# Delta rule: log decays spread over partitions by a transfer, and the next weights loaded in seven parts

## The diff under test

The sums G are stored to DRAM once, a row of 512 numbers for each step. In each step the DMA queue reads the row of the next step into all 128 partitions of one half of the tile Gm. At the step's top GpSimd masks the half that was loaded one step ahead, and the exponentials read it in place of PSUM. The three matmuls of a step and their constants are gone. TensorE's transposes of Zf wait for the copy of K out of their bank, no longer for the exponentials. The weights of the next pair of heads are loaded in seven parts, one in each of steps 0 to 6.

```diff
+        Gm = sb("Gm", [P, 2, U, P])
...
+        A_g = nc.dram_tensor("dr_g", (SLOTS + 1, U * P), F32, kind="Internal").ap()
...
+                sp.wait_ge(rows_set, 4)
+                rows = A_g[0:SLOTS, :].rearrange("(q c) (b hh n) -> hh q (c b) n", c=NC, b=B, hh=2)
+                for hh in range(2):
+                    sp.dma_start(rows[hh], Grows[hh::2]).then_inc(g_stored, 16)
+                sp.wait_ge(g_stored, 48)
...
-                    last = nc.tensor.matmul(bank[4 + t // 4][0:3 * H, (t % 4) * P:(t % 4 + 1) * P],
-                                            G3[:, t, :, :].rearrange("p a h -> p (a h)"), ident[:], start=True, stop=True)
+                    last = nc.tensor.transpose(bank[4 + t // 4][0:H, (t % 4) * P:(t % 4 + 1) * P], nG[:, t, :], ident[:])
...
+                    nc.scalar.activation(Grows[:, 4 * n:4 * n + 4, :].rearrange("p t n -> p (t n)"), bank[4 + n][0:H, :],
+                                         ACT.Copy, scale=-1.0).then_inc(rows_set, 1)
...
-                nc.vector.scalar_tensor_tensor(Grest[:], nG[:], -1.0, G16[:, 0], ALU.mult, ALU.subtract).then_inc(split_steps, 1)
...
+                def decays_from_memory(s, c):
+                    sp.wait_ge(exp_ready.sem, exp_ready.before(s - 1))
+                    settled()
+                    sp.wait_ge(decay_ready.sem, decay_ready.before(s))
+                    settled()
+                    sp.dma_start(Gm[:, c % 2].rearrange("p u n -> p (u n)"),
+                                 A_g[ds(s + 1, 1), :].rearrange("a n -> (a n)").partition_broadcast(P)).then_inc(decay_in.sem, 16)
...
+                def next_weights(q, par, c, s):
+                    if c < 5:
+                        sp.wait_ge(convolved.sem, convolved.after(s - 3))
+                        settled()
+                        for i in ((0, 1), (2,), (3,), (4,), (5,))[c]:
+                            load_piece(sp, q + 1, 1 - par, i)
+                    elif c == 5:
+                        sp.wait_ge(gate_projected.sem, gate_projected.after(s - 3))
+                        settled()
+                        load_gate(sp, q + 1, 1 - par)
+                    elif c == 6:
+                        sp.wait_ge(out_ready.sem, out_ready.after(s - 3))
+                        settled()
+                        load_out(sp, q + 1, 1 - par)
...
                         if more or c < NC - 1:
+                            sp.wait_ge(rhs_ready.sem, rhs_ready.after(s))
+                            settled()
+                            decays_from_memory(s + 1, c + 1)
                             am_to_memory(s, c)
...
-                        if more and c == 1:
-                            sp.wait_ge(convolved.sem, convolved.after(s - 3))
-                            settled()
-                            for i in range(6):
-                                load_piece(sp, q + 1, 1 - par, i)
...
+                        if more:
+                            next_weights(q, par, c, s)
...
+                def mask_decays(s, c):
+                    pool.wait_ge(decay_in.sem, decay_in.after(s))
+                    settled()
+                    nc.gpsimd.affine_select(out=Gm[:, c % 2], in_=Gm[:, c % 2], compare_op=ALU.is_ge, fill=NEG, base=0,
+                                            pattern=[[0, U], [1, P]], channel_multiplier=-1).then_inc(decay_ready.sem, 1)
...
                             stage_front(s)
+                            mask_decays(s, c)
                             squares(s, c)
...
-                        last = nc.scalar.activation(Ex[:, u, :], bank[7][:, u * P:(u + 1) * P], ACT.Exp,
+                        last = nc.scalar.activation(Ex[:, u, :], Gm[:, c % 2, u, :], ACT.Exp,
                                                     bias=vecF[:, 1, u:u + 1])
...
-                def sum_decays(s, c, hp):
-                    pe.wait_ge(k_copied.sem, k_copied.after(s))
-                    nc.tensor.matmul(bank[7][:], ident16[:], causal16[:], start=True, stop=False, skip_group_check=True)
-                    for hh in range(2):
-                        last = nc.tensor.matmul(bank[7][:].rearrange("p (b h n) -> p b h n", b=B, h=2)[:, :, hh, :],
-                                                Sel[:, ds(2 * hp + hh, 1), :].rearrange("p a n -> p (a n)"),
-                                                GT[:, (c + 1) % NC, :].rearrange("p (b n) -> p b n", b=B),
-                                                start=False, stop=True, skip_group_check=True)
-                    last.then_inc(decay_ready.sem, 1)
...
-                def turn_z(s, exps):
-                    pe.wait_ge(exp_ready.sem, exps)
+                def turn_z(s, copied):
+                    pe.wait_ge(k_copied.sem, copied)
...
-                            sum_decays(s, c, q + 1 if c == NC - 1 else q)
```

More of the change, by code:

```diff
@@ L251, in delta_rule @@
         vecB_all = sb("vecB_all", [P, SLOTS + 2, 3, U])
-        Sel = sb("Sel", [P, H + 2, P], BF16)
-        GT = sb("GT", [P, NC, B * P], BF16)
+        Gm = sb("Gm", [P, 2, U, P])
         QK = sb("QK", [P, RING, 2, U, P])
@@ L281, in delta_rule @@
         spread_done = sem("spread_done")
-        split_steps = sem("split_steps")
+        g_stored = sem("g_stored")
         G_turned = sem("G_turned")
-        sel_steps = sem("sel_steps")
         rows_cleared = sem("rows_cleared")
@@ L333, in delta_rule @@
             beta = sb1("beta", [P, NC * B, H])
[L334 to L337, removed]
+            Grows = sb1("Grows", [H, NC * B, P])
             n0 = BlockNorm(nc, tools, ctx1, "n0", ident, half, X, None, None, bank[6:8], depth=4)
@@ L353, in _ @@
                     load_out(sp, 0, w)
+                sp.wait_ge(rows_cleared, 1)
+                sp.dma_start(A_g[SLOTS:SLOTS + 1, :], zeros[0:1].rearrange("p u n -> p (u n)")).then_inc(g_stored, 16)
+                sp.wait_ge(rows_set, 4)
[3 more added lines that the diff above has]
+                sp.wait_ge(g_stored, 48)
             @block.gpsimd
@@ L358, in _ @@
                 nc.gpsimd.memset(zeros[:], 0.0).then_inc(zeros_set, 1)
-                nc.gpsimd.memset(GT[:], 0.0).then_inc(rows_cleared, 1)
                 n0.pool_x(pool, 0)
@@ L396, in _ @@
                 nc.tensor.matmul(bank[2][:, 0:NC * B * H], ones[:], gf, start=True, stop=True).then_inc(sums_ready, 1)
-                pe.wait_ge(split_steps, 6)
+                pe.wait_ge(G_neg, 1)
                 for t in range(NC * B):
-                    last = nc.tensor.matmul(bank[4 + t // 4][0:3 * H, (t % 4) * P:(t % 4 + 1) * P],
-                                            G3[:, t, :, :].rearrange("p a h -> p (a h)"), ident[:], start=True, stop=True)
+                    last = nc.tensor.transpose(bank[4 + t // 4][0:H, (t % 4) * P:(t % 4 + 1) * P], nG[:, t, :], ident[:])
                 last.then_inc(G_turned, 1)
@@ L431, in _ @@
                 act.wait_ge(G_turned, 1)
-                act.wait_ge(rows_cleared, 1)
                 for n in range(4):
-                    nc.scalar.activation(GT[0:3 * H, 2 * n:2 * n + 2, :].rearrange("p c n -> p (c n)"), bank[4 + n][0:3 * H, :],
-                                         ACT.Copy).then_inc(rows_set, 1)
+                    nc.scalar.activation(Grows[:, 4 * n:4 * n + 4, :].rearrange("p t n -> p (t n)"), bank[4 + n][0:H, :],
+                                         ACT.Copy, scale=-1.0).then_inc(rows_set, 1)
             @block.vector
@@ L446, in _ @@
                 n0.dve_norm_x(dve, 3)
[L447 to L452, removed]
                 dve.wait_ge(ab_ready, 1)
@@ L476, in _ @@
                 nc.vector.tensor_scalar(nG[:], running, -1.0, None, ALU.mult).then_inc(G_neg, 1)
-                dve.wait_ge(G_neg, 1)
-                nc.vector.tensor_scalar(G16[:, 0], nG[:], -1.0, None, ALU.mult).then_inc(split_steps, 1)
-                dve.wait_ge(split_steps, 1)
-                nc.vector.scalar_tensor_tensor(Grest[:], nG[:], -1.0, G16[:, 0], ALU.mult, ALU.subtract).then_inc(split_steps, 1)
[L482 to L487, removed]
                 dve.wait_ge(G_exp, 2)
@@ L504, in _ @@
                 dve.wait_ge(G_neg, 1)
-                dve.wait_ge(rows_cleared, 2)
+                dve.wait_ge(rows_cleared, 1)
                 spread(vecF_all[:, :SLOTS, 0, :], beta)
@@ L579, in delta_rule @@
         kq_ready = per_slot("kq_ready", 2, -1)
+        decay_in = per_slot("decay_in", 16, -1)
         decay_ready = per_slot("decay_ready", 1, -1)
@@ L701, in pair_of_heads @@
                             blocks_from_memory(s)
-                        if more and c == 1:
-                            sp.wait_ge(convolved.sem, convolved.after(s - 3))
-                            settled()
-                            for i in range(6):
-                                load_piece(sp, q + 1, 1 - par, i)
[L707 to L713, removed]
+                        if more:
+                            next_weights(q, par, c, s)
+                decays_from_memory(-1, -1)
```

(13 more changed lines are left out.)

## The program it belongs to

```python
beta = jax.nn.sigmoid(bb) * 2.0
g = -jnp.exp(A_log) * jax.nn.softplus(a + dt_bias)
q = _l2norm(q) * DK ** (-0.5)
k = _l2norm(k)
...
def step(S, inp):
    qt, kt, vt, gt, bt = inp
    S = S * jnp.exp(gt)[..., None, None]
    v_old = jnp.einsum('bhk,bhkv->bhv', kt, S)
    delta = (vt - v_old) * bt[..., None]
    S = S + jnp.einsum('bhk,bhv->bhkv', kt, delta)
    ot = jnp.einsum('bhk,bhkv->bhv', qt, S)
    return (S, ot)
```

## Where the time went without the edit

| what | before |
|---|---|
| time, median of 3 runs | 2755.37 us (2754.47 to 2755.71) |
| the profiled execution's own time, its span | 2762.57 us, 2760.7 us |
| busy: TensorE, VectorE, ScalarE, GpSimd | 91%, 63%, 53%, 38% |
| GT matmuls (L1177, L1179), times and median each | 65 x 389 ns, 130 x 273 ns |
| ScalarE's exponentials (L879), times and mean each, 100 to 1560 us | 256 x 370 ns |
| TensorE idle ahead of the transposes of Zf (L1244) | 32.8 us in 26 waits, ended by ScalarE's Zf |
| ScalarE idle ahead of Zf (L923), 100 to 1560 us | 21.1 us, 20.9 of it ended by GpSimd's factor f |
| GpSimd idle ahead of its first product (L762), 700 to 1000 us | 18.4 us in 12 waits for the transfer into Db |

### One profiled run, no edit

The page is one execution under the profiler, slowest core; times in us unless marked ns, Lnnn a source line. Parts: engine busy times, 40 slices in busy tenths (PEclk is TensorE's granted clock), DMA queues, the critical chain, the costliest instruction groups (busy, mean ns, idle before and its releaser), DMA issues. The chain is left out here.

```text
span 2760.7 us, 67058 instructions
## 1 busy us (share of the span) xinstructions
PE 2515.2 (91%) x21859; PEld 1791.6 (65%) x21859; DVE 1726.3 (63%) x4084; ACT 1468.3 (53%) x4198; POOL 1042.5 (38%) x3038
## 2 busy tenths in 40 slices
PE   5999999999999999999999859995888886999998
PEld 4787878888888788888788725552333333565554
DVE  5676777777777677777777535544677765454442
ACT  2677777777777777777777511110555551111111
POOL 3466666666666566666666411101000000010000
PEclk9999999999999999999999979996899998999999
DMA  2121211211212112112111030001133214232322
GB/s 72 33 53 44 52 48 42 54 48 45 54 43 52 48 41 52 48 47 52 43 41 41 24 115 1 1 0 30 33 56 54 47 28 113 44 46 29 57 44 40
DMA packets 296076, 125.39 MB, mean 45 GB/s; under 512 B 121168, under 2 KB 290640, under 8 KB 295728
## 3 DMA queue, kind: packets, MB, share of 16 engines
q1 hardware_dynamic: 295728, 121.05, 20.3%
HBM read 80.29 MB, written 23.72 MB: 38 GB/s over the span
## 5 line engine op out<-in xcount | busy, mean ns | idle before, releaser
L1016 DVE SCALAR_TENSOR_TENSOR dr_conv<-PS,dr_cw,dr_conv 128x256 f32<-128x256 f32 x1185 | 571.6, 483 | 94.0 <-ACT dr_conv L860 63.0
L1154 PE MATMUL PS<-Xc,dr_Wp 128*128 128x262 f32 x1584 | 446.9, 405 | 10.8 <-PEq L645 6.4
L1154 PEld LDWEIGHTS PS<-Xc,dr_Wp 128*128 128x128 f32 x1584 | 273.8, 193 | 49.1 <-issue 10.4
L762 POOL TENSOR_TENSOR dr_Dm<-dr_Db 32x14 f32<-32x14 f32 (+6 forms) x896 | 231.5, 258 | 139.0 <-DMA dr_Db<-dr_am 78.9
L766 POOL TENSOR_TENSOR dr_Db<-dr_Db,dr_Dm 32x14 f32<-32x14 f32 (+6 forms) x896 | 237.4, 265 | 71.0 <-POOL dr_Dm L762 0.3
L192 POOL TENSOR_TENSOR n_rstd<-n_rstd,half 128x4 f32<-128x4 f32 x16 | 16.9, 1056 | 647.1 <-DVE n_rstd L148 647.1
L860 ACT ACTIVATE dr_conv<-PS,dr_cw 128x256 f32<-128x256 f32 x395 | 189.3, 479 | 127.8 <-PE PS L1154 127.7
L2010 ACT ACTIVATE at_PT<-PS 128x512 f32<-128x512 f32 (+3 forms) x384 | 170.5, 490 | 123.7 <-PE PS L1927 101.5
L2029 DVE TENSOR_REDUCE at_mx<-PS 128x1 f32<-128x128 f32 (+7 forms) x256 | 181.1, 752 | 85.7 <-PE PS L1900 84.0
L2277 PE MATMUL PS<-XT,ex_W 128*128 128x512 f32 x512 | 230.8, 593 | 0.0
L2335 ACT ACTIVATE do_sg<-PS 128x512 f32<-128x512 f32 x80 | 47.8, 597 | 318.3 <-PE PS L2277 318.3
(11 more groups left out here) (263 smaller groups left out, 5756.3 us busy)
## 6 DMA issues: line engine op xcount, KB each, us to landing
dr_am<-dr_AM SPq DMA_DIRECT2D x64, 256.0 KB, 2.3
dr_Tm<-dr_t SPq DMA_DIRECT2D x64, 256.0 KB, 2.9
dr_Xm<-dr_x SPq DMA_DIRECT2D x64, 256.0 KB, 3.4
do_cwB<-do_cw_rows SPq DMA_DIRECT2D x64, 256.0 KB, 8.5
dr_Wp<-in_L_W_qkv SPq DMA_DIRECT2D x96, 64.0 KB, 1.9
at_qs<-at_QP SPq DMA_DIRECT2D x96, 64.0 KB
at_ks<-at_QP SPq DMA_DIRECT2D x96, 64.0 KB
ex_W<-in_w SPq DMA_DIRECT2D x16, 256.0 KB, 5.4
```

Source lines behind the costliest of these rows:

```text
L762: nc.gpsimd.tensor_tensor(prod, Db[:, 0:k, k:k + 1].broadcast_to([P // BLK * U, k, n]), Db[:, k:k + 1, k + 1:].broadcast_to([P // BLK * U, ...
L1016: ins = nc.vector.scalar_tensor_tensor(out, src[:, :, j:j + P], cw[:, w, hh, kind, j:j + 1], out, ALU.mult, ALU.add)
L1154: last = nc.tensor.matmul(bank[i % 2][:, 0:B * CW].rearrange("p (b n) -> p b n", b=B), Wp[:, w, k, kind, hh, :], Xc[:, (c + 2) % NC, k, :, ...
```

## Measured

New time over old: 1.004, so close to no change.

| what | before | after |
|---|---|---|
| median in the comparison | 2755.37 us (2754.18 to 2756.47, 5 runs) | 2769.31 us (2761.63 to 2770.91, 5 runs) |
| profiled execution's own time, its span | 2762.57 us, 2760.7 us | 2769.31 us, 2767.5 us |

The ratio is 1.004, with a 95% interval of 1.0027 to 1.0054: the change made the kernel slower, by 13.9 us between the medians.

The account below looks back on a forecast made before the run. The prediction took ScalarE's unpaused chain, not busy TensorE, to set the pace. Exponentials 5.6 us and transfers 1 us, the rest 0, gave 2755.4 + 6.6 = 2762 us; range 2749 to 2779 us in 8 of 10 cases.

Parts of the forecast that it names:

- 0.1 us a step there would be 6 us more, and I count 1 us: DMA queue: spread transfer and small weight parts, issued right behind the transfer GpSimd waits for, counted as 1 us more.
- The exponentials, "5.6 us": ScalarE's chain: exponentials reading SBUF, not PSUM, cost about 0.14 us more a step, counted in 40 steps: 5.6 us.
- The three matmuls, "0 to 0.1 us a step": TensorE's loop: without them TensorE is up to 0.45 us earlier but waits for ScalarE; gain 0 to 0.1 us a step.
- The strongest way to the other side: TensorE's early start carries through to the scaling: 0.2 us a step back, 2743 us; faster by over 0.2% given 0.18.
- The mask, "0": GpSimd: the new mask costs 0.63 us a step, falling into an idle time of 3.89 us; cost 0.
- The setup, "0": Setup before the loop: loses a chain of VectorE splits and gains a store; net cost 0.

## Afterwards

### Why the prediction was right in direction and too small by half

The kernel was predicted at 2762 us and took 2769.31: slower, as forecast, but by 13.9 us where 6.6 were summed, and the sum was made of the wrong term.

**The main cause.** The transfer that loads the blocks into Db is what GpSimd waits for in nearly every step, and GpSimd and the DMA queue run a closed cycle that sets the step. Before, another transfer followed it on the same queue in two steps of eight, those in which a burst of weights began; after the change the weight parts, the spread transfer (the row of G read into all 128 partitions) or both follow it in nearly every step (59 of 61). A Db transfer with something behind it reaches GpSimd later: 3.44 against 3.04 us in the kernel before, 3.49 against 3.17 us in the changed kernel with its spread transfer left out, both within one execution. From before to after the mean from the issue of that transfer to GpSimd's first product on Db rose from 3.24 to 3.73 us, 30.6 us in 63 steps; the other parts of GpSimd's cycle gave 12.5 us of it back, and the cycles took 18.1 us more between the two profiles, for 13.9 us between the timed medians. (That is against a quick execution of before. Against another, slower one the rise was 18 us, and the cycles took 6 us more.) Either follower is enough. With the spread transfer alone, dead, in the kernel before, the time rose by 16.5 us (ratio 1.0061); with the weight parts alone, and no spread transfer, the changed kernel was at 1.0059; with both at 1.004.

**The step that failed: "0.1 us a step there would be 6 us more, and I count 1 us".** The prediction named the place and the mechanism, that the spread transfer and the weight parts are issued right behind the Db transfer, and mis-sized it. It measured 0.29 to 0.49 us a step at the place itself, by which profile of before is taken, and 13.9 us net in the timed medians. The count was a guess, though the trace of before could have given it: its own bursts sit behind the same transfer in two steps of eight, and there the first product came 0.26 us later (3.44 against 3.17 us). For the other 47 steps that makes an estimate of 12 us.

**The exponentials, "5.6 us".** Reading SBUF in place of PSUM was to make ScalarE's chain 0.14 us longer, in 40 steps. The size of the operation was right and the consequence wasn't: four exponentials took 1.28 us from SBUF, against 1.15 us from PSUM, but the quickest steps took 22.4 us before and after. ScalarE's squares and copies ahead of the table load took 1.95 us in the median after (603.90 to 605.85 in one step), 2.06 us before. So most of the 0.13 us was taken up just ahead of it, and none of the lost time is put down to it: the kernel before with the dead transfer has the old exponentials and lost as much. That slower was forecast at all was thus in the main luck: 5.6 of the 6.6 us stood for a cost that no run shows in the time.

**The three matmuls, "0 to 0.1 us a step".** TensorE, done earlier without them, was to wait that much longer for ScalarE's scaling of Z into Zf. Right. TensorE waits for ScalarE's Zf at the same place, 52.9 us in 63 waits in place of 20.0 in 22, and starts 0.14 us after ScalarE ends, as before. The strongest way to the other side, 0.2 us a step carried through, did not happen.

**The mask, "0".** It was to fall into idle time of GpSimd. Right: 0.64 us, in the idle time ahead of the squares Qsq, which shrank from 246.9 to 215.6 us.

**The setup, "0".** Nearly right: a chain of VectorE went and a store came, and the first transposes of Zf start 2.3 us earlier (101.94 us, before 104.26).

**Not foreseen, and of little weight.** TensorE's program became shorter, and at the loop's jumps back it now waits for its instructions, 1.59 us at the first. The three steps that hold a jump took 25.41 us each in the mean, in place of 23.21, in the profiles, 6.6 us in all. With the loop moved back by small matmuls in idle time they took 23.77 us, and the kernel was at 1.0034 (1.0022 to 1.0045) in place of 1.004 (1.0027 to 1.0054); with the spread transfer left out, moving the loop changed nothing (1.0059 both). A gain from it isn't shown, and it isn't the main cause.

**What stays open.** No kernel ran with the rest of the change and nothing behind the Db transfer, so that the time comes back then is argued from the steps that have nothing behind them. Against it stands that in the changed kernel without the spread transfer the few cycles with an early Db were no shorter than the others (23.03 against 22.91 us), as another wait of the cycle was longer in them. Nor is it settled why the two followers together cost no more than either alone, why the changed kernel was slower still with its weights in bursts (1.0092), or at which point of a transfer's way the delay arises.

### What to carry to other kernels

Before moving or adding a transfer, look at what stands ahead of it on its queue: if that is one that the critical engine waits for, size the delay from steps of the same trace that already have something behind it, and multiply by the steps that will. Spreading a burst evenly can turn a delay in few steps into one in nearly all of them, so small and often is no gain by itself (beside the spread transfer it still did better than bursts, 1.004 against 1.0092). A place in the step behind a transfer that nobody waits for may be better; no run here tried it. And when an experiment takes out the suspect and the loss stays, look for a second part of the change that does the same thing in its stead.

### What the runs showed of the hardware

- A small transfer (32 KB) is complete later when another is issued about 0.6 to 1.2 us behind it on its queue, and by how much seems to hang on what follows. Read at GpSimd's first product: with weight pieces of 64 or 128 KB behind it, 0.3 to 0.4 us later within one execution (3.44 against 3.04 to 3.17 us in the kernel before, 3.49 against 3.17 us without the spread transfer, where a few steps had a larger follower); with 256 KB behind it, 3.85 us in the median of seven steps of that kernel and 3.80 us in 46 steps of the kernel with the dead transfer; with 32 KB, 3.14 us in 13 steps, hardly later than with nothing. The last is from one quick execution, so that the size decides is an inference. The Trainium skill, "DMA: Bandwidth & Descriptors", section "Queues, rings and completion order", says that a queue of SyncE uses one ring on each of the same 16 DMA engines, that each takes descriptors in ring order, and that data writes hold no barrier between them. The traces agree as far as they show it: a transfer issued later still changes when the earlier one is complete.
- Instructions are fetched in pieces of one size, and TensorE can wait for them at a loop's jump back. The DMA table of the page of after has

```profile
q8 instruction: 182, 2.98, 0.5%
```

which is packets, MB and share: 2.98 MB / 182 = 16.4 KB each (in the trace every one of the 182 has 16384 bytes). With the closing branch 46 instructions past a multiple of 256 (by a count of the program; only two places were tried), TensorE stood idle for 1.59 us at the first jump (1.30 us at the second, and not at the first, without the spread transfer); with it 186 past one, not at all. Moved into the bad place, the kernel before stood idle at each of its three jumps, 2.05 to 2.25 us, and its jump steps took 25.07 us in place of 23.21. In those three a piece of instructions was fetched 4.3 to 4.5 us after the branch; at the well-placed jumps of before none between 3 and 8 us. The Trainium skill, "Advanced Engine Details and Errata", section "ISA Cache", gives a cache line of 16 KB, 256 instructions; the trace agrees with the size.
- 140 increments of a semaphore in TensorE's setup put off the first transposes of Zf by 17.3 us, 116 of them by 13.8 us: about 0.12 us each in the mean.
